# Two items of a mixture-of-experts pass: all full-array matmuls in one run, row numbers copied by VectorE, narrower gathered rows

## The chip, the cores and the metric

The kernel runs on one core of a Trainium2 chip. The metric is the device time of one execution in microseconds (us). The kernel before takes 329.46 us, the median of three runs (329.03 to 329.47). The engines are named as in the profile: PE (TensorE, matmul), PEld (its weight loads), DVE (VectorE), ACT (ScalarE), POOL (GpSimd), SP (SyncE, here a queue for DMAs).

## The reference, cut to what matters

A small vision tower: 576 tokens (16 images, 36 patches each) of 192 features pass through a patch embedding, a quantized attention with 12 heads and a mixture of experts. The change lies in the last part:

```
logits = z @ Wg.T; sig = sigmoid(logits)              # 128 experts
topk_idx = top_k(sig + e_bias, 6); topk_w = 2.5 * sig[topk_idx] / sum
token_buf, w_buf = tokens and weights of each expert, at most CAP = 192 slots
xb = z[token_buf]                                      # [E, CAP, 192]
g, u = split(xb @ W_gate_up, 2)                        # 464 + 464 columns
yb = (silu(g) * u) @ W_down * w_buf                    # [E, CAP, 192]
routed[token_buf] += yb
out = h + routed + (silu(z @ Wsg) * (z @ Wsu)) @ Wsd
```

Everything here is float32.

## The kernel before, in words

First come embedding, attention, normalization and routing (up to about 155 us of the profile), then the shared expert, which computes while the lists of the routed experts are made, and then a loop over *passes*. With these inputs there are 13 passes: 12 turns of a hardware loop on each engine (`Fori(0, more)`) and a last one written out behind it. At the end the sums are read back, added to the shared result and stored.

A pass works on two items of 128 rows each. Item 0, "upper" (`j = 0`, semaphores `_even`), holds 128 tokens of a big expert. Item 1, "lower" (`j = 1`, `_odd`), holds in its rows 0 to 63 the rest of the same big expert and in rows 64 to 127 the tokens of a small expert. For each item:

- POOL copies the item's row numbers from the list `rows_at` to a column of `at` (`take`, L525) and gathers 128 rows of `z_rows` from memory to `xt` by an indirect DMA (L530). A row has 192 features, the last 64 of them once more, and 128 weights of experts: 384 columns.
- PE turns the rows (`turn_x`, L1070: two transposes of 128 columns to PSUM bank 4, which give features 0 to 127, and features 128 to 191 twice, in partitions 0 to 63 and 64 to 127). ACT copies both to `xT` (`turned_rows`, L761) and takes each row's weight to `cur` (L777, L781, L782).
- PE computes gate and up. The features 0 to 127 are a product over all rows of the array. The 64 last features of gate and of up are two products over half the array's rows each, which run beside one another: gate in rows 0 to 63 and up in rows 64 to 127. Their weights are the small tensor `b_low` (copied by ACT, L765) and a third of `s_gu`. The lower item's two halves are besides two halves of the array's columns, since each has weights of its own.
- ACT applies silu (`gated`, L769), DVE multiplies by up and by the weight (`product`, L1541), PE turns the result (`turn_inner`, L1126), DVE copies it (`turned_inner`, L1545), PE multiplies by the down weights (`upper_down` L1136, `lower_down` L1142 and L1143), DVE copies the result to `yrow` (`out_of`, L1549), and POOL adds the rows to sums in memory by an indirect DMA (`add_upper` L535, `add_lower` L540), again with numbers that it has copied itself.

DVE also makes the lists three passes ahead: `hot_of_big` (L1505) and `hot_of_small` (L1510) compare places, PE sums them (`ids`, L1064), and DVE writes `rows_at` (L1515, L1520, L1521). SP loads the weights: big ones two passes deep (`b_gu`, `b_d`), small ones in single buffers (`s_gu`, `s_d`): `s_gu` may be loaded when the lower item's up product is done (`u_done[1]`), `s_d` when its down product is done (`yy_done`).

A float32 matmul takes two instructions in the records (`x2`), a transpose one. The *form* of the array is the cut of a matmul in rows and columns: 128*128 for the full one, 64*128 for halves of the rows, 128*64 for halves of the columns, 64*64 for quarters. A record such as "116*64" names rows and columns of the weights; 116 rows need all rows of the array, so this one is of form 128*64. PE's order in one turn, by forms (Rows 3 show it in time):

1. `turn_inner(0)`: full
2. `lower_product`: 128*64, then 64*64, then 128*64
3. `turn_x(0)` of the next pass, `upper_down`, `turn_inner(1)`, first matmul of the next `upper_product`: full
4. its 64-feature products: 64*128
5. its last matmul, `turn_x(1)`, `ids`: full
6. `lower_down`: 128*64

These are eight changes of form a pass. The order on each engine is that in which the code is written; semaphores alone tie the engines together.

## Time and profile before

| what | value |
|---|---|
| median of 3 runs | 329.46 us |
| profiled execution, its own time | 329.48 us |
| its span (first to last instruction) | 327.6 us |
| PE busy | 254.0 us, 78% |
| DVE busy | 172.0 us, 53% |
| POOL busy | 131.0 us, 40% |
| ACT busy | 108.5 us, 33% |
| chain that ended last | PE 62%, DVE 15%, issue 7%, DMA 5%, POOL 5% |

The profile is of one execution. Its span is 1.9 us shorter than its time, and its time is that of the median within 0.02 us, so a difference in the span is taken as a difference in the time. A start in the rows is in us from the start of the span. The chain of work that ended last is followed back from the last instruction, at each step to what released it or to the instruction before it on its engine; the length of a piece in it is the time that it added, while the timeline gives an instruction's whole duration, which for pipelined matmuls is longer. The turns of the loop lie between 181 and 304 us.

### The profile page before, as it was taken

The numbers are of one execution on the slowest core, as the hardware profiler recorded it, in microseconds if no ns is written. First come the engines' busy times: TensorE is split into PE (matmuls) and PEld (weight loads), VectorE is DVE, ScalarE is ACT, GpSimd is POOL, SyncE is SP. The second block draws the span as 40 slices with busy tenths as digits, with TensorE's granted clock in tenths as the row PEclk, the third lists the DMA queues.
The fourth block names the chain that finished last, engine by engine and source line by source line (L and its number), as shares of the span: only waits on it lengthen the run. The fifth ranks groups of instructions, "written<-read, shape, count | busy, mean of one in ns | idle before, by whom it ended". The sixth has DMA issues, their size and how long they took to land.

```text
span 327.6 us, 5723 instructions
## 1 busy us (share of the span) xinstructions
PE 254.0 (78%) x1639; PEld 151.1 (46%) x1639; DVE 172.0 (53%) x423; ACT 108.5 (33%) x239; POOL 131.0 (40%) x154
## 2 busy tenths in 40 slices
PE   4998951030728639999999999999999999999800
PEld 1784631030615414466557554645556455565500
DVE  0066489935635886763500456554556555656414
ACT  0044359823344423434325231332313223133100
POOL 8100000290300040225523266666666666666540
PEclk9999985555556978999999999999999999999985
DMA  7940000000000014302920378998889878778435
GB/s 246 316 171 0 1 0 1 0 2 0 0 0 2 0 41 129 95 0 51 367 74 12 134 212 270 277 280 239 261 253 283 273 237 248 244 252 282 119 76 166
DMA packets 20107, 45.96 MB, mean 140 GB/s; under 512 B 3751, under 2 KB 10292, under 8 KB 20094
## 3 DMA queue, kind: packets, MB, share of 16 engines
q1 hardware_dynamic: 13392, 38.27, 34.6%
q0 software_dynamic: 6032, 7.01, 9.5%
q10 hardware_dynamic: 670, 0.53, 0.6%
q8 instruction: 6, 0.10, 0.1%
q14 instruction: 7, 0.06, 0.1%
HBM read 42.83 MB, written 5.43 MB: 147 GB/s over the span
## 4 chain that ended last, share of the span: by engine, by line
PE 62%; DVE 15%; issue 7%; DMA 5%; POOL 5%; ACT 3%; SPq 1%; ACTq 0%; POOLq 0%; DVEq 0%
PE ps L1142 5%; PE ps L861 4%; PE ps L1136 4%; PE ps L1126 4%; PE ps L1106 4%; PE ps L1108 4%; PE ps L1113 3%; PE ps L1120 3%; PE ps L1116 3%; PE ps L1027 3%; PE ps L1102 3%; PE ps L891 2%; PE ps L995 2%; PE ps L1070 2%; PE ps L991 2%
## 5 line engine op out<-in xcount | busy, mean ns | idle before, releaser
L530 POOL DMA_INDIRECT xt<-z_rows,at x28 | 36.7, 1309 | 21.0 <-POOL at L525 20.2
L769 ACT ACTIVATE silu_g<-ps 128x464 f32<-128x464 f32 x26 | 14.5, 558 | 66.9 <-PE ps L1118 45.2
L474 POOL PARTITION_ALL_REDUCE gm<-am x10 | 4.6, 464 | 79.0 <-DVE am L1432 13.8
L1541 DVE SCALAR_TENSOR_TENSOR inner<-ps,cur,silu_g 128x464 f32<-128x464 f32 x26 | 18.2, 701 | 32.4 <-PE ps L1108 20.2
L1549 DVE COPY yrow<-ps 128x192 f32<-128x192 f32 x26 | 9.3, 358 | 31.9 <-DMA sums_low<-yrow,at 12.9
L525 POOL COPY at<-rows_at 128x1 int32 (+1 forms) x54 | 21.3, 395 | 11.7 <-ACT cur L777 9.4
L535 POOL DMA_INDIRECT sums_up<-yrow,at x13 | 20.9, 1606 | 11.0 <-ACT cur L782 5.9
L540 POOL DMA_INDIRECT sums_low<-yrow,at x13 | 20.8, 1598 | 10.5 <-POOL at L525 10.1
L851 PE MATMUL ps<-idle 128*128 128x512 bf16 x61 | 18.6, 468 | 8.2 <-DVEq L1435 7.0
L518 POOL TENSOR_TENSOR sh_i<-sh_g,sh_u 128x464 f32<-128x464 f32 x9 | 10.5, 1170 | 35.4 <-ACT sh_u L744 25.1
L1505 DVE TENSOR_TENSOR one_hot<-place,slot_b 96x1152 bf16<-96x1152 bf16 x15 | 20.2, 1348 | 1.7 <-issue 1.7
L1545 DVE COPY innerT<-ps 116x512 f32<-116x512 f32 x26 | 17.9, 690 | 4.5 <-PE ps L1126 3.5
L1142 PE MATMUL ps<-b_d,innerT 116*64 x104 | 19.7, 332 | 0.8 <-DVE innerT L1545 0.8
L1143 PE MATMUL ps<-s_d,innerT 116*64 116x192 f32 x104 | 19.7, 332 | 0.0
L1136 PE MATMUL ps<-b_d,innerT 116*128 x104 | 19.2, 327 | 0.0
L913 PE MATMUL ps<-ident_b,v_rep 96*108 96x96 bf16 x32 | 3.2, 293 | 19.9 <-POOL v_rep L486 19.9
L861 PE MATMUL ps<-cw,xp 128*96 128x192 f32 x72 | 15.1, 366 | 3.7 <-DMA xp<-in_patches 3.7
L1136 PEld LDWEIGHTS ps<-b_d,innerT 116*128 116x128 f32 x104 | 16.6, 190 | 0.7 <-issue 0.7
L1126 PE MATMUL ps<-cst,inner 128*116 128x128 f32 x104 | 16.3, 279 | 0.0
L861 PEld LDWEIGHTS ps<-cw,xp 128*96 128x96 f32 x72 | 12.6, 182 | 6.4 <-issue 6.1
L851 PEld LDWEIGHTS ps<-idle 128*128 128x128 bf16 x61 | 6.8, 116 | 17.9 <-DVEq L1435 7.3
L1142 PEld LDWEIGHTS ps<-b_d,innerT 116*64 116x64 f32 x104 | 13.2, 136 | 2.6 <-issue 1.0
(256 smaller groups left out, 602.2 us busy)
## 6 DMA issues: line engine op xcount, KB each, us to landing
b_gu<-in_w_gate_up SPq DMA_DIRECT2D x14, 696.0 KB
s_gu<-in_w_gate_up SPq DMA_DIRECT2D x13, 696.0 KB, 4.6
b_d<-in_w_down SPq DMA_DIRECT2D x14, 384.0 KB
s_d<-in_w_down SPq DMA_DIRECT2D x13, 384.0 KB, 3.3
xp<-in_patches SPq DMA_DIRECT2D x6, 288.0 KB, 9.4
sh_gu<-in_ws_gu SPq DMA_DIRECT2D x2, 696.0 KB, 11.0
sums_low<-zrow POOLq DMA_DIRECT2D x1, 1008.0 KB
sh_d<-in_ws_down SPq DMA_DIRECT2D x2, 384.0 KB, 12.7
```

The costliest lines, as they stand in the source:

```text
L525: pool.tensor_copy(at[:, j:j + 1], rows_at[:, bass.ds(column, 1), which:which + 1].rearrange("p a b -> p (a b)")).then_inc(at_ready[j], 1)
L530: pool.indirect_dma_start(xt[:, j, :], None, z_rows[:, :], bass.IndirectOffsetOnAxis(at[:, j:j + 1], 0), bounds_check=last_x, oob_is_err=F ...
L535: pool.indirect_dma_start(sums_up[:, :], bass.IndirectOffsetOnAxis(at[:, 2:3], 0), yrow[:, 0, :], None, bounds_check=last_up, oob_is_err=F ...
L540: pool.indirect_dma_start(sums_low[:, :], bass.IndirectOffsetOnAxis(at[:, 3:4], 0), yrow[:, 1, :], None, bounds_check=last_low, oob_is_err ...
L851: pe.matmul(ps[:, bank, :], idle[:, 0:128], idle[:, :], start=True, stop=True)
L861: pe.matmul(dst, xp[:, t, c, :], cw[:, c, :], start=(c == 0), stop=False)
L1126: mm = pe.transpose(ps[0:DOWN_ROWS, 2, c * ROWS:(c + 1) * ROWS], inner[:, c * DOWN_ROWS:(c + 1) * DOWN_ROWS], ident)
L1136: mm = pe.matmul(ps[:, 3, 0:D], innerT[:, c, :], big_down(slot, c), start=(c == 0), stop=(c == DOWN_PARTS - 1))
L1142: pe.matmul(ps[0:REST, 3, 0:D], innerT[:, c, 0:REST], big_down(slot, c), start=(c == 0), stop=(c == DOWN_PARTS - 1))
L1143: mm = pe.matmul(ps[REST:ROWS, 3, 0:D], innerT[:, c, REST:ROWS], s_d[0:DOWN_ROWS, c, :], start=(c == 0), stop=(c == DOWN_PARTS - 1))
L1505: dve.tensor_tensor(one_hot[:, :, 0:CAP], place[:, :, bass.ds(big, 1)].to_broadcast([TT, NT, CAP]), slot_b[:, :].unsqueeze(1).to_broadcast ...
L1541: dve.scalar_tensor_tensor(inner[:], ps[:, 1, 0:INNER], cur[:, j:j + 1], silu_g[:], ALU.mult, ALU.mult).then_inc(inner_ready[j], 1)
```

## The change

PE's loop body is put in another order, in which the full-array work stands together and the gate and up products of the *next* pass's lower item move into the turn of the loop as well: one turn now ends with the 64*128, 64*64 and 128*64 products of the next pass and `lower_down` of this one. Since both items' products are then in PSUM at once, gate and up of the lower item get banks 5 and 7, and `xT`, `silu_g`, `inner` and `innerT` become double. The lower item's 64-feature products stand ahead of its other ones.

POOL no longer copies row numbers: DVE does (`take`, after's L1533), at four places of its loop, and POOL waits for it. Gathered rows have 320 columns: the 64 last features are there once. `turn_x` turns them once (64 partitions of PSUM), and ACT copies them twice, to partitions 0 to 63 and 64 to 127 (three ACTIVATEs in place of one). DVE's order is changed to match: lists first, then the copies of item 0, then those of item 1, and both products next to each other.
On PE, the stretch of the loop of the kernel before from the turned first product to the first down product (L1126 is `turn_inner(0)`, L1113 to L1121 `lower_product`, L1070 `turn_x(0)`, L1136 `upper_down`):

```order
L1126 MATMUL ps<-cst,inner 116x128 x4
L1167 REGISTER_ALU
L1113 ISA
L1113 MATMUL ps<-b_gu,xT 64x464
L1114 MATMUL ps<-s_gu,xT 64x464
L1116 MATMUL ps<-b_low,xT 64x464 x2
L1118 MATMUL ps<-s_gu,xT 64x464 x2
L1120 ISA
L1120 MATMUL ps<-b_gu,xT 64x464
L1121 MATMUL ps<-s_gu,xT 64x464
L1194 ISA
L1070 MATMUL ps<-cst,xt 128x128 x2
```

Here two full stretches enclose the three forms of the lower item. In the changed kernel these products stand at the end of the turn, straight ahead of the down product that has the same form as the last of them (L1119 is `turn_inner(1)`, L1100 `upper_last`, L1108 to L1113 `lower_product`, L1135 and L1136 `lower_down`):

```order
L1119 MATMUL ps<-cst,inner 116x128 x4
L1100 MATMUL ps<-b_low,xT 128x464 x2
L1108 MATMUL ps<-b_low,xT 64x464 x2
L1110 MATMUL ps<-s_gu,xT 64x464 x2
L1112 MATMUL ps<-b_gu,xT 64x464
L1113 MATMUL ps<-s_gu,xT 64x464
L1112 MATMUL ps<-b_gu,xT 64x464
L1113 MATMUL ps<-s_gu,xT 64x464
L1135 MATMUL ps<-b_d,innerT 64x192
L1136 MATMUL ps<-s_d,innerT 64x192
```

Four changes of form are left: into 64*128, into 64*64, into 128*64, and back to full at the start of the next turn.

On PE, the start of the changed loop (L1062 and L1063 are `turn_x(0)`, L1057 `ids`, L1119 `turn_inner(0)`, L1095 the new `upper_first`):

```order
L1062 MATMUL ps<-cst,xt 128x128
L1063 MATMUL ps<-cst,xt 64x128
L1185 ISA
L1186 REGISTER_ALU
L1057 MATMUL ps<-ids_b,one_hot 128x3 x12
L1119 MATMUL ps<-cst,inner 116x128 x4
L1095 ISA
L1095 MATMUL ps<-b_gu,xT 128x464
L1095 ISA
L1095 MATMUL ps<-b_gu,xT 128x464
```

Between the turning of `xt` and the first product that needs the turned rows stand `ids` and one `turn_inner`; in the kernel before `upper_down` and a `turn_inner` stood there.

On POOL, one turn of the loop before (L530 gather, L535 and L540 sums) and then the same of the changed kernel:

```order
L525 COPY at<-rows_at 128x1
L530 DMA xt<-z_rows,at 128x384
L594 ISA
L525 ISA
L525 COPY at<-rows_at 128x1
L535 DMA sums_up<-yrow,at 672x192
```

```order
L524 DMA xt<-z_rows,at 128x320
L586 ISA
L529 DMA sums_up<-yrow,at 672x192
L524 DMA xt<-z_rows,at 128x320
L534 DMA sums_low<-yrow,at 1344x192
```

The copies are gone from POOL; they stand on DVE.

The diff, cut to its core:

```diff
+GATE_BANKS, UP_BANKS = (0, 5), (1, 7)
-XCOLS = XWIDE + E
+XCOLS = D + E
-        xT = moe("xT", [128, 2, ROWS])
+        xT = moe("xT", [128, 2, 2, ROWS])
...
@@ POOL
                 for j in range(2):
 
-                    pool.wait_ge(listed, after)
+                    pool.wait_ge(at_ready[j], after)
                     pool.wait_ge(x_loaded[j], landed_x)
                     pool.wait_ge(xT_done[j], soon)
                     pool.wait_ge(noted[j], soon)
-                    pool.sem_inc(pool_passed, 1)
-                    take(j, soon, after)
...
-            take(2, more, passes)
-            pool.wait_ge(lower_added, 16 * passes)
-            pool.sem_inc(pool_passed, 1)
-            take(3, more, passes)
+            pool.wait_ge(at_ready[2], passes)
             pool.wait_ge(y_ready[0], passes)
             pool.sem_inc(pool_passed, 1)
             add_upper()
+            pool.wait_ge(lower_added, 16 * passes)
+            pool.sem_inc(pool_passed, 1)
+            pool.wait_ge(at_ready[3], passes)
             pool.wait_ge(y_ready[1], passes + 1)
...
@@ ACT
-                act.activation(xT[:, :, :], ps[:, 4, 0:2 * ROWS].rearrange("p (a c) -> p a c", a=2), ACT.Copy).then_inc(xT_ready[j], 1)
+                act.activation(xT[:, j, 0, :], ps[:, 4, 0:ROWS], ACT.Copy)
+                for up in range(2):
+                    ins = act.activation(xT[up * LOWER_D:(up + 1) * LOWER_D, j, 1, :], ps[0:LOWER_D, 4, ROWS:2 * ROWS], ACT.Copy)
+                ins.then_inc(xT_ready[j], 1)
...
@@ ACT, loop
+                big, small = expert(i + 1), expert(i + (RANKS + 1))
+                act.wait_ge(xT_done[0], soon)
+                turned_rows(0)
+                act.wait_ge(x_loaded[0], 16 * soon)
+                act.wait_ge(inner_ready[0], now)
+                act.sem_inc(act_passed, 1)
+                note_upper(big)
+                act.wait_ge(big_gu_loaded, 16 * soon)
                 act.wait_ge(g_done[1], now)
                 act.sem_inc(act_passed, 1)
                 lower_rows((i + 1) % RING)
                 act.wait_ge(xT_done[1], soon)
                 turned_rows(1)
...
+                act.wait_ge(g_done[0], soon)
+                gated(0)
+                act.wait_ge(g_done[1], soon)
+                gated(1)
...
@@ PE
-                for kc in range(2):
-                    mm = pe.transpose(ps[:, 4, kc * ROWS:(kc + 1) * ROWS], xt[:, j, kc * UPPER_D:(kc + 1) * UPPER_D], ident)
-                mm.then_inc(xT_done[j], 1)
+                pe.transpose(ps[:, 4, 0:ROWS], xt[:, j, 0:UPPER_D], ident)
+                pe.transpose(ps[0:LOWER_D, 4, ROWS:2 * ROWS], xt[:, j, UPPER_D:D], ident).then_inc(xT_done[j], 1)
...
+            def upper_first(slot):
+                for up in range(2):
+                    pe.matmul(ps[:, (GATE_BANKS, UP_BANKS)[up][0], 0:INNER], xT[:, 0, 0, :], big_upper(slot, up), start=True, stop=False)
+
+            def upper_last():
+                for up in range(2):
+                    mm = pe.matmul(ps[:, (GATE_BANKS, UP_BANKS)[up][0], 0:INNER], xT[lower_d(up), 0, 1, :], b_low[lower_d(up), :], start=False, stop=True)
+                    mm.then_inc((g_done, u_done)[up][0], 1)
...
@@ PE, loop
                 pe.wait_ge(x_loaded[0], 16 * soon)
+                pe.wait_ge(xT_ready[1], now)
...
                 turn_x(0)
                 pe.wait_ge(one_hot_ready, 2 * i + 8)
                 pe.wait_ge(listed, i + 3)
                 pe.sem_inc(pe_passed, 1)
                 ids()
+                pe.wait_ge(inner_ready[0], now)
...
+                turn_inner(0)
+
+                pe.wait_ge(big_gu_loaded, 16 * soon)
+                pe.wait_ge(xT_ready[0], soon)
+                pe.wait_ge(silu_ready[0], now)
...
+                upper_first(other)
+                down_of_upper(slot, now)
+                pe.wait_ge(x_loaded[1], 16 * soon)
...
+                turn_x(1)
+                pe.wait_ge(inner_ready[1], now)
...
+                turn_inner(1)
+
+                pe.wait_ge(b_low_ready, soon)
...
+                upper_last()
+                pe.wait_ge(small_gu_loaded, 16 * soon)
+                pe.wait_ge(xT_ready[1], soon)
+                pe.wait_ge(silu_ready[1], now)
...
+                lower_product(other)
                 down_of_lower(slot, now)
...
@@ DVE, loop
                 dve.wait_ge(ids_done, i + 4)
                 found_rows()
                 dve.wait_ge(found_ready, i + 4)
                 list_rows(i + AHEAD)
+                dve.wait_ge(listed, i + 3)
+                dve.wait_ge(x_loaded[0], 16 * soon)
+                take(0, soon)
                 dve.wait_ge(iT_done[0], now)
                 turned_inner(0)
+                hot_of_small(expert(i + (RANKS + AHEAD + 1)))
+                big_ahead = expert(i + (AHEAD + 1))
                 dve.wait_ge(upper_added, 16 * now)
+                take(2, i)
                 dve.wait_ge(yy_done, 2 * i + 1)
                 out_of(0)
                 dve.wait_ge(iT_done[1], now)
                 turned_inner(1)
+                dve.wait_ge(x_loaded[1], 16 * soon)
+                take(1, soon)
                 hot_of_big(big_ahead)
+                for j in range(2):
+                    product_of(j, soon)
                 dve.wait_ge(lower_added, 16 * now)
+                take(3, i)
                 dve.wait_ge(yy_done, 2 * i + 2)
                 out_of(1)
```

## Rows read from the trace of the kernel before

**Rows 1.** Windows, two passes: length, busy PE, PEld, DVE, ACT, POOL, PEclk, DMA, GB/s.

```profile
202.10:212.30 10.20, 10.20 (x75) 5.58 (x73) 5.71 (x11) 2.96 (x8) 6.88 (x9) 1.00 0.86 262
212.30:222.80 10.50, 10.33 (x75) 5.51 (x73) 5.70 (x11) 2.96 (x8) 7.18 (x9) 1.00 0.88 262
```

**Rows 2.** Timeline of POOL, half a pass: start, us, instruction, [idle before].

```profile
280.59 1.59 POOL L530 DMA_INDIRECT xt<-z_rows,at  x1 [0.82 <-POOL at L525]
...
283.23 1.60 POOL L535 DMA_INDIRECT sums_up<-yrow,at  x1 [0.85 <-ACT cur L782]
...
285.84 1.14 POOL L530 DMA_INDIRECT xt<-z_rows,at  x1 [0.81 <-POOL at L525]
```

**Rows 3.** Chain that ended last, one pass: start, us added, what.

```profile
205.56 0.37 PE ps L1070 x2
205.93 1.30 PE ps L1136 x8
207.23 0.44 PE ps L1126 x4
207.67 0.78 PE ps L1102 x2
208.45 0.98 PE ps L1106 x4
209.43 0.97 PE ps L1108 x2
210.40 0.22 PE ps L1070 x2
210.62 0.28 PE ps L1064 x12
210.91 0.31 PE ps L1142
...
212.36 0.58 PE ps L1126 x4
212.94 0.53 PE ps L1113
...
213.48 0.38 PE ps L1113
...
215.74 0.37 PE ps L1070 x2
```

**Rows 4.** Timeline of ACT ahead of the loop.

```profile
174.06 0.38 ACT L761 ACTIVATE xT<-ps 128x256 f32<-128x256 f32 x1 [0.58 <-PE ps L1070]
174.34 0.58 ACT L765 ACTIVATE b_low<-b_gu 128x464 f32<-128x464 f32 x1
175.36 0.33 ACT L757 ACTIVATE sh_y<-ps 128x192 f32<-128x192 f32 x1 [0.44 <-PE ps L1027]
```

**Rows 5.** Timeline of the last pass behind the loop.

```profile
309.65 0.69 DVE L1545 COPY innerT<-ps 116x512 f32<-116x512 f32 x1
...
310.45 0.35 PE L1142 MATMUL ps<-b_d,innerT 116*64 x1 [0.83 <-DVE innerT L1545]
...
312.01 0.36 DVE L1549 COPY yrow<-ps 128x192 f32<-128x192 f32 x1 [1.66 <-PE ps L1143]
...
314.21 1.55 POOL L540 DMA_INDIRECT sums_low<-yrow,at  x1 [0.31 <-issue]
```

**Rows 6.** Chain that ended last, the two sums and the reading back.

```profile
308.32 2.76 DMA sums_low<-yrow,at
...
312.32 3.46 DMA sums_up<-yrow,at
...
317.26 0.43 SPq L437
```

**Rows 7.** Groups of ACT's instructions, 191.6 to 304.3 us: busy, mean ns, idle before.

```profile
L777 ACT ACTIVATE cur<-xt 128x1 f32 x11 | 2.2, 203 | 12.4 <-issue 12.4
```

**Rows 8.** DMA issues: count, KB each, median us to landing.

```profile
s_gu<-in_w_gate_up SPq DMA_DIRECT2D x13, 696.0 KB, 4.6
```

More of the change, by code:

```diff
@@ L520, in _ @@
             last_x, last_up, last_low = pool.to_reg(TOKENS), pool.to_reg(TOKENS), pool.to_reg(2 * SUM_ROWS - 1)
-            def take(j, column, turn):
-                which = (0, 1, 0, 2)[j]
-                pool.tensor_copy(at[:, j:j + 1], rows_at[:, bass.ds(column, 1), which:which + 1].rearrange("p a b -> p (a b)")).then_inc(at_ready[j], 1)
-                pool.wait_ge(at_ready[j], turn)
             def rows_of_item(j):
@@ L571, in _ @@
                 pool.wait_ge(noted[j], 1)
-                take(j, 1, 2)
+                pool.wait_ge(at_ready[j], 2)
                 rows_of_item(j)
@@ L595, in _ @@
                         pool.sem_inc(pool_passed, 1)
-                        take(2, i, now)
+                        pool.wait_ge(at_ready[2], now)
                         pool.wait_ge(y_ready[0], now)
@@ L602, in _ @@
                         pool.sem_inc(pool_passed, 1)
-                        take(3, i, now)
+                        pool.wait_ge(at_ready[3], now)
                         pool.wait_ge(y_ready[1], soon)
@@ L833, in _ @@
                 act.wait_ge(x_loaded[1], 16 * soon)
+                act.wait_ge(inner_ready[1], now)
                 act.sem_inc(act_passed, 1)
                 note_lower(big, small)
-            act.wait_ge(g_done[1], passes)
-            act.wait_ge(inner_ready[0], passes)
-            gated(1)
+                act.wait_ge(g_done[0], soon)
+                gated(0)
+                act.wait_ge(g_done[1], soon)
+                gated(1)
             act.wait_ge(last_added, 2)
@@ L1115, in lower_product @@
                 for up in range(2):
-                    pe.matmul(ps[some[0], up, 0:INNER], xT[lower_d(up), 1, some[0]], b_low[lower_d(up), :], start=(up == 1), stop=(up == 0))
+                    pe.matmul(ps[some[0], banks[up], 0:INNER], xT[lower_d(up), 1, 1, some[0]], b_low[lower_d(up), :], start=True, stop=False)
                 for up in range(2):
-                    mm = pe.matmul(ps[some[1], up, 0:INNER], xT[lower_d(up), 1, some[1]], s_gu[lower_d(up), 2 * INNER:THIRDS], start=(up == 1), stop=(up == 0))
@@ L1135, in upper_down @@
                 for c in range(DOWN_PARTS):
-                    mm = pe.matmul(ps[:, 3, 0:D], innerT[:, c, :], big_down(slot, c), start=(c == 0), stop=(c == DOWN_PARTS - 1))
+                    mm = pe.matmul(ps[:, 3, 0:D], innerT[:, 0, c, :], big_down(slot, c), start=(c == 0), stop=(c == DOWN_PARTS - 1))
                 mm.then_inc(yy_done, 1)
@@ L1191, in _ @@
                 slot, other = i % RING, (i + 1) % RING
[L1193 removed]
                 pe.wait_ge(x_loaded[0], 16 * soon)
+                pe.wait_ge(xT_ready[1], now)
+                pe.sem_inc(pe_passed, 1)
                 turn_x(0)
[L1196 to L1205 removed]
                 pe.wait_ge(one_hot_ready, 2 * i + 8)
@@ L1521, in list_rows, with take @@
                 dve.tensor_scalar(column_of[:, 2:3], found[:, 1:2], cst[:, C_INDEX + 2:C_INDEX + 3], cst[:, C_INDEX + 3:C_INDEX + 4], ALU.add, ALU.min).then_inc(listed, 1)
+            def take(j, column):
+                which = (0, 1, 0, 2)[j]
+                dve.tensor_copy(at[:, j:j + 1], rows_at[:, bass.ds(column, 1), which:which + 1].rearrange("p a b -> p (a b)")).then_inc(at_ready[j], 1)
             dve.wait_ge(tables_ready, 1)
@@ L1539, in product, with product_of @@
             def product(j):
-                dve.scalar_tensor_tensor(inner[:], ps[:, 1, 0:INNER], cur[:, j:j + 1], silu_g[:], ALU.mult, ALU.mult).then_inc(inner_ready[j], 1)
+                dve.scalar_tensor_tensor(inner[:, j, :], ps[:, UP_BANKS[j], 0:INNER], cur[:, j:j + 1], silu_g[:, j, :], ALU.mult, ALU.mult).then_inc(inner_ready[j], 1)
             def turned_inner(j):
-                dve.tensor_copy(innerT[:, :, :], ps[0:DOWN_ROWS, 2, 0:DOWN_PARTS * ROWS].rearrange("p (a c) -> p a c", c=ROWS)).then_inc(iT_ready[j], 1)
+                dve.tensor_copy(innerT[:, j, :, :], ps[0:DOWN_ROWS, 2, 0:DOWN_PARTS * ROWS].rearrange("p (a c) -> p a c", c=ROWS)).then_inc(iT_ready[j], 1)
             def out_of(j):
                 dve.tensor_copy(yrow[:, j, :], ps[:, 3, 0:D]).then_inc(y_ready[j], 1)
-            dve.wait_ge(u_done[0], 1)
-            dve.wait_ge(silu_ready[0], 1)
-            dve.wait_ge(noted[0], 1)
-            product(0)
+            hot_of_big(expert(AHEAD))
+            hot_of_small(expert(RANKS + AHEAD))
+            def product_of(j, turn):
+                dve.wait_ge(u_done[j], turn)
+                dve.wait_ge(silu_ready[j], turn)
+                dve.wait_ge(noted[j], turn)
+                product(j)
+            dve.wait_ge(listed, AHEAD)
+            for j in range(2):
+                dve.wait_ge(x_loaded[j], 16)
+                take(j, 1)
+            for j in range(2):
+                product_of(j, 1)
             dve.wait_ge(sh_y_ready, SHARED_TILES + 1)
@@ L1592, in _ @@
             turned_inner(0)
-            dve.wait_ge(u_done[1], passes)
-            dve.wait_ge(silu_ready[1], passes)
-            dve.wait_ge(noted[1], passes)
-            product(1)
             dve.wait_ge(upper_added, 16 * passes)
+            take(2, more)
             dve.wait_ge(yy_done, 2 * more + 1)
@@ L1602, in _ @@
             dve.wait_ge(lower_added, 16 * passes)
+            take(3, more)
             dve.wait_ge(yy_done, 2 * passes)
```

125 lines of the change are left out of this document (47 added, 78 removed).

## The prediction

> **What bounds the kernel now.** I looked first at the windows. In two passes of the loop PE is busy for the whole of one (10.20 of 10.20 us, clock 1.00) and for all but 0.17 us of the other [rows 1]. So the loop, 12 turns, goes at PE's speed. The chain of waits says the same: from one `turn_x(0)` (L1070) to the next, 205.56 to 215.74, is 10.18 us, and every piece is PE's [rows 3]. The reader is to see that equal work has two prices there. The four transposes L1126 add 0.44 inside a full-array stretch and 0.58 behind a product in column halves. L1102 adds 0.78, L1108, the same matmul in another bank, 0.97. The first part of L1113 adds 0.53, the second 0.38. L1070 adds 0.22 or 0.37. The first L1142 adds 0.31, where L1136, of the same 192 columns, adds 1.30 / 8 = 0.16. The dear ones are each the first of another array form: about 0.15, and 0.20 where 128 columns of weights have to be loaded.
>
> POOL is nearly as full. From the gather at 280.59 to the gather at 285.84 is 5.25 us, two of them are a pass, and between gather (1.59) and add (1.60) lies 283.23 - 282.18 = 1.05 us for a copy of 128 numbers and the wait for it [rows 2]. The windows show POOL busy 6.88 of 10.20 without those waits [rows 1]. If PE alone got faster, POOL would hold the pass near 10.1 us.
>
> **The change, PE.** I add a turn in the new order from the pieces of [rows 3]: `turn_x(0)` behind a form change 0.37; `ids` 0.28; `turn_inner(0)` 0.44; `upper_first`, two matmuls of two parts, 4 x 0.39 = 1.56; `upper_down` 1.30; `turn_x(1)` 0.22; `turn_inner(1)` 0.44; `upper_last` in form 64*128 0.98; lower 64*64 products 0.53 + 0.38 + 0.02 = 0.93; first pair of 128*64 products 0.93; second pair, now without a change, 4 parts by two beside each other, 0.78; `lower_down` without a change 8 x 0.163 = 1.30. The sum is 9.53. The same sum for the old order, with eight changes, is 10.16, against 10.18 measured. So PE's own gain is 0.64 us a pass.
>
> The narrow transpose has 64 columns of weights. I take it at the price of the wide one, 0.11, with no change of form, since its encoded masks are the full array's. The rows show no transpose of 64 columns: its bounds are 0.05 (half the columns) and 0.11 + 0.11 for a two-part one, and 0.15 for each change of form on either side.
>
> **What is late next.** `upper_first` needs `xT`. Before, 1.30 + 0.44 of PE's work lay between turning and use; now it is `ids` and `turn_inner`, 0.28 + 0.44 = 0.72. ACT's part gets longer. A copy of 256 columns takes 0.38 and the next one starts 0.28 after it, a copy of 192 columns takes 0.33 [rows 4]. That is 0.8 ns a column, so a copy of 128 columns takes about 0.28 and the next follows 0.18 later. The three copies take 0.18 + 0.18 + 0.28 = 0.64. Time from the start of the turn: `turn_x(0)` done at 0.37, copies from 0.41 to 1.05, then 0.11 as between the end of DVE's copy at 310.34 and PE's matmul at 310.45 [rows 5], and about 0.1 for the register instruction that carries this wait: 1.26 to 1.3. PE would be ready at 1.09. So a new wait of about 0.2 a pass; I take 0.22, bounds 0 and 0.45. The pass becomes 9.75.
>
> Other waits, in the same time. DVE must give `innerT` of item 0 by 1.30 + 1.56 = 2.9. `ids` ends at 0.65, then come `found` and the lists (about 0.7, as before), a copy of row numbers (0.2), and the copy L1545 of 0.69 [rows 5]: 2.4 to 2.8. It fits, barely. `inner` of item 0: `upper_last` ends at 5.8, silu and product end by 8.2, needed at 10.4. `inner` of item 1: gate done at 7.8, product at 9.4, needed at 14.1. ACT loads two table values a turn, 12.4 / 11 = 1.13 us of sequencer time [rows 7]; they now stand behind `gated(1)`, which is issued at 7.8, and are needed at 10.1: hidden. DVE's four new copies cost nothing: its busy share is 5.71 of 10.20 [rows 1].
>
> POOL loses four copies and four waits of 0.8 to 1.05, some 4 us a pass [rows 2]. Its turn is then 6 to 7 us, so it no longer bounds anything; gathers and adds are issued soon after they may be.
>
> **The sum**, against the profiled span of 327.6 (time 329.48, median 329.46, so one baseline). (a) Twelve turns: 10.18 to 9.75, -5.2. (b) Two passes before were 0.3 longer than the rest, as one shows [rows 1], with 0.17 us of PE idle and POOL busy to the brim. I read that as lateness passed on from POOL, which goes: 2 x 0.3 = -0.6. (c) Outside the loop three changes of form fewer, -0.5; but in the last pass the copy of `innerT` of item 0 was hidden under the lower products and now stands alone like the one of item 1, whose wait was 0.83 [rows 5]: +0.9. Together +0.4. (d) Behind the last `out_of(1)`, done at 312.01 + 0.36 = 312.37, the add was issued at 314.21 only [rows 5]: POOL had first waited for an older add (2.76 from 308.32), copied numbers and issued the upper add [rows 6]. Now both number copies are ahead and the upper add is out 3 us earlier: -1.8. An add takes 2.76 to 3.46 to land, and the reads of those sums began at 317.26, which is 3.05 after issue [rows 6]; I add 0.1 for a landing that nothing hides now. (d) is -1.7. Sum: -5.2 - 0.6 + 0.4 - 1.7 = -7.1. The span is 320.5, the time 322.4. With no wait for `xT` it is 319.8, with 0.45 a pass 325.2.
>
> **The rivals.**
>
> *The loop stalls more than 0.22 a pass, on ACT or DVE.* Two margins above are of 0.1 to 0.5. If a pass is 10.05, the time is 322.4 + 12 x 0.30 = 326.0. For it: short margins on two engines; against it: each was computed with the dearer numbers.
>
> *The narrow transpose is not of the full form.* Then each `turn_x` has a change into 128*64 and one out of it: four more a pass, 0.60, eight in all as before, and PE gains nothing: 10.13 to 10.2 a pass, time about 328.2. If the transpose also takes two parts like a plain float32 matmul, 2 x 0.11 more make it 10.35, with the `xT` wait 10.40: 12 x 0.22 = +2.6, outside the loop +0.8, less the 1.9 of (b) to (d), +1.5: 331.0, slower. It is slower from a pass of 10.33 on. For it speaks that 64 output partitions are what every 128*64 product has; against it the encoded masks.
> The Trainium skill ("TensorEngine Tiling (Array Packing)", Restrictions) says that tiling by columns switches off the transpose mode for float32 inputs. By that rule the second of these times would hold if the transpose were tiled; no row of the kernel before shows such a transpose.
>
> *Weights come late.* All four loads of a turn are now issued within 1.5 us, `s_gu` first. DMA is already at 0.86 to 0.88 [rows 1]. `s_gu` lands 4.6 us after its issue [rows 8]. Its window was 7.4 us (from the end of the lower products to the next ones, 10.18 - 3 x 0.93) and becomes 9.75 + 5.8 - 8.7 = 6.9. If the four transfers are served in turn instead of in order, `s_gu` lands with the last, 8 us after issue: a pass of 10.75, +12 x 1.0: 334.4. Against it: `b_gu` was issued 0.7 us behind it before, and 4.6 us is too short for both to have shared.
>
> **How the numbers follow.** Forecast 0.63. More stall, still faster 0.20. Narrow transpose: 0.03 for the 328.2, 0.05 for the slower one. Late weights 0.05. The drains are saved nowhere, for a reason that I don't see, and the wait for `xT` comes on top: 10.16 + 0.22 = 10.38 a pass, 12 x 0.20 less 1.9, 330.0: 0.04, half of it slower. What this kernel's measurement can tell is about 0.2%, 0.7 us. Faster 0.63 + 0.20 + 0.03 = 0.86, slower 0.05 + 0.05 + 0.02 = 0.12, same 0.02. The range is the forecast with its bounds, 319.8 to 325.2, widened to take in most of the second case and something for an error in (d): 319.3 to 327.6.
>
> **What would show it.** In the profile after: the second pair of 128*64 products and the first down product without an extra 0.15, right; L1063 and L1057 without one, the masks decide. Turns 9.75 us apart; less, and ACT's copies are quicker than I think. A wait of PE at L1095 for `xT`, 0.2. POOL idle for 3 us a pass, waiting for DVE. The last lower add issued within 0.1 us of `yrow`. I am wrong if PE waits at L1129 for `innerT` or at L1108 to L1113 for `s_gu`, if L1063 has two records or a record named 128*64 with a gap on both sides, or if turns are over 10.2 apart.

## The result: 12% slower

The changed kernel took 372.6 us (median of 4 runs, 367.0 to 374.8), where the kernel before took 329.3. The ratio is 1.122, 95% interval 1.109 to 1.135. It leaves out the two slow runs, 374.8 and the profiled one with 373.3, which are over 1.5% above the fastest, and so compares 369.4, the middle of 367.0 and 371.9. The prediction was 322.4 us with a range of 319.3 to 327.6. It is wrong in sign and by 50 us. The profiled run's span is 371.1, 43.5 more than the 327.6 before.

From the page of the changed kernel: two rows of the slices (busy share of PE, granted clock, both in tenths), then the chain that ended last by engine, and the loads of `s_gu` (count, KB each, median us to landing).

```profile
span 371.1 us, 5760 instructions
...
PE   4998820217392989999998779779779788788730
...
PEclk9898965555578889999999887898898798899985
...
PE 44%; DMA 19%; DVE 14%; issue 9%; SPq 6%; ACT 3%; POOL 3%; ACTq 0%; POOLq 0%; DVEq 0%
...
s_gu<-in_w_gate_up SPq DMA_DIRECT2D x13, 696.0 KB, 5.0
```

The reader is to see three things. In the loop (from about slice 20 on) PE's digit is no longer 9 throughout: two of three slices show a 7 or an 8. PEclk falls with it. And the chain holds DMA for 19% and SP's queue for 6% of the span, where it held 5% and 1% before. The landing of `s_gu` itself is hardly longer: 5.0 us in the median, against 4.6 [rows 8].

Windows of the changed kernel, each from one `turn_x(0)` to the next (length, busy PE, PEld, DVE, ACT, POOL, clock, DMA, GB/s), the counterpart of [rows 1]:

```profile
186.24:196.99 10.75, 9.85 (x75) 5.82 (x73) 6.47 (x15) 3.85 (x13) 3.72 (x3) 1.00 0.54 169
196.99:211.61 14.62, 11.50 (x74) 6.11 (x73) 6.16 (x15) 3.60 (x12) 5.26 (x4) 0.88 0.61 183
211.61:227.24 15.63, 12.90 (x74) 6.70 (x73) 6.16 (x15) 3.60 (x12) 5.26 (x4) 0.78 0.56 170
227.24:241.01 13.77, 11.61 (x75) 6.48 (x73) 6.16 (x15) 3.60 (x12) 5.26 (x4) 0.88 0.62 192
```

From the second turn (196.99) to the twelfth (338.86) it is 141.87 / 10 = 14.19 us a turn, where 10.18 was measured before and 9.75 predicted. Ten times that difference of 4.0 is 40 of the 43.5 us. DMA is busy for 0.56 to 0.62 of a turn instead of 0.86, so the transfers aren't what is short. POOL's part fell, as predicted: 6.88 to 5.26 us busy a pass. The waits, 185 to 344 us (total, times, longest), name the place:

```profile
PE ps L1108 <- DMA s_gu<-in_w_gate_up: 22.5, 10, 2.9
```

L1108 is the first matmul of `lower_product`. The chain of waits of one turn shows what stands ahead of it: start, us added, what.

```profile
227.15 0.16 PE ps L1135
...
227.54 0.34 SPq L399
...
228.11 0.34 SPq L390
...
229.03 0.28 SPq L381
...
229.72 0.27 SPq L381
...
230.49 4.74 DMA s_gu<-in_w_gate_up
235.24 0.14 issue
235.37 0.61 PE ps L1108 x2
```

This is read from the top. The lower down products end at 227.3. Only then does SP, at once, issue `s_d` (L399) and `b_d` (L390), go round its loop, load two table values (L381), and at 230.49 issue `s_gu`. The buffer `s_gu` had been free since the lower products had read it, at 225.4, 1.9 us before the down products ended. SP had not been able to look: its queue works in order, and ahead of `wait u_done` stood `wait yy_done`. The kernel before had the same code in SP. But there PE ran `lower_down` of an item ahead of `lower_product` of the next, so `yy_done` came before `u_done`, and SP was never held. The new order of PE turns the two round, while SP's order stayed.

So a turn is a circle: end of `lower_down` to issue of `s_gu` 3.25, landing 4.74, 0.14, `lower_product` and `lower_down`. For the two last the engine needs 0.94 + 1.60 + 1.41 = 3.95 at the full clock (pieces of the fastest kernel, shown further down), which would make a turn of about 12.1. But they run behind PE's wait, and there the clock falls in most turns. PE in that turn: start, us, matmul, [idle before]:

```profile
232.42 1.05 PE L1100 MATMUL ps<-b_low,xT 64*128 64x464 f32 x4
...
235.37 0.61 PE L1108 MATMUL ps<-b_low,xT 64*64 64x464 f32 x2 [1.90 <-DMA s_gu<-in_w_gate_up]
...
236.77 0.98 PE L1112 MATMUL ps<-b_gu,xT 128*64 x1
...
237.54 0.98 PE L1112 MATMUL ps<-b_gu,xT 128*64 x1
...
239.09 0.52 PE L1135 MATMUL ps<-b_d,innerT 116*64 x1
...
239.41 0.52 PE L1135 MATMUL ps<-b_d,innerT 116*64 x1
```

The parts of L1112 follow each other by 0.77 instead of 0.38 (L1113 in [rows 3]), those of L1135 by 0.32 instead of 0.16: the low level of the clock, 1.2 instead of 2.4 GHz. In this turn the clock fell 1.4 us behind the wait and was low for 3.3 us, and the two steps took 241.01 - 235.37 = 5.64; in the one before it was low from the first product on, for 6 us, and they took 227.24 - 220.31 = 6.93. Of the ten turns seven have a clock of 0.88, two of 0.78 or 0.79, and the last one of 1.00, with a wait as long as in this one:

```profile
326.76:338.86 12.10, 9.91 (x74) 5.85 (x73) 6.16 (x15) 3.60 (x12) 5.26 (x4) 1.00 0.65 201
...
334.91 0.61 PE L1108 MATMUL ps<-b_low,xT 64*64 64x464 f32 x2 [1.92 <-DMA s_gu<-in_w_gate_up]
```

Its 12.10 us are the circle without the clock's part.

### The profile page after: what moved, and what is told of

It reads as the page before. It is cut to its first block, busy times and chain, and to the rows that moved or that the text cites. A ratio compares the mean times of both kernels' runs of the same rounds, so it can differ in the third digit from the quotient of the medians.

```text
span 371.1 us, 5760 instructions
## 1 busy us (share of the span) xinstructions
PE 270.4 (73%) x1639; PEld 161.1 (43%) x1639; DVE 179.0 (48%) x479; ACT 116.9 (32%) x291; POOL 111.3 (30%) x100
## 4 chain that ended last, share of the span: by engine, by line
PE 44%; DMA 19%; DVE 14%; issue 9%; SPq 6%; ACT 3%; POOL 3%; ACTq 0%; POOLq 0%; DVEq 0%
DMA s_gu<-in_w_gate_up 15%; PE ps L1112 9%; PE ps L1135 5%; PE ps L1108 4%; PE ps L854 3%; PE ps L1020 3%; SPq L381 3%; PE ps L884 3%; DMA pos<-in_pos_table 3%; PE ps L988 2%; PE ps L984 2%; PE ps L987 2%; PE ps L1009 1%; SPq L390 1%; SPq L399 1%
## 5 line engine op out<-in xcount | busy, mean ns | idle before, releaser
L534 POOL DMA_INDIRECT sums_low<-yrow,at x13 | 20.6, 1582 | 75.2 <-DVE yrow L1565 75.2
L524 POOL DMA_INDIRECT xt<-z_rows,at x28 | 30.0, 1071 | 17.9 <-ACT cur L772 10.1
L1112 PE MATMUL ps<-b_gu,xT 128*64 (+1 forms) x52 | 35.0, 814 | 0.0
L1113 PE MATMUL ps<-s_gu,xT 128*64 128x464 f32 x52 | 35.0, 814 | 0.0
L1108 PE MATMUL ps<-b_low,xT 64*64 64x464 f32 x52 | 16.4, 709 | 24.0 <-DMA s_gu<-in_w_gate_up 24.0
L764 ACT ACTIVATE silu_g<-ps 128x464 f32<-128x464 f32 x26 | 14.5, 558 | 58.2 <-PE ps L1113 55.0
L753 ACT ACTIVATE xT<-ps 128x128 f32<-128x128 f32 x26 | 7.2, 277 | 65.0 <-PE ps L1063 65.0
L1095 PE MATMUL ps<-b_gu,xT 128*128 (+1 forms) x52 | 23.5, 575 | 3.8 <-issue 3.8
L1135 PE MATMUL ps<-b_d,innerT 116*64 x104 | 21.4, 353 | 0.8 <-DVE innerT L1561 0.8
L1135 PEld LDWEIGHTS ps<-b_d,innerT 116*64 116x64 f32 x104 | 16.1, 156 | 13.3 <-issue 11.0
L1136 PE MATMUL ps<-s_d,innerT 116*64 116x192 f32 x104 | 21.4, 353 | 0.0
L1112 PEld LDWEIGHTS ps<-b_gu,xT 128*64 128x64 f32 x52 | 8.3, 184 | 24.0 <-issue 24.0
```

Source lines behind the costliest of these rows:

```text
L524: pool.indirect_dma_start(xt[:, j, :], None, z_rows[:, :], bass.IndirectOffsetOnAxis(at[:, j:j + 1], 0), bounds_check=last_x, oob_is_err=F ...
L534: pool.indirect_dma_start(sums_low[:, :], bass.IndirectOffsetOnAxis(at[:, 3:4], 0), yrow[:, 1, :], None, bounds_check=last_low, oob_is_err ...
L1095: pe.matmul(ps[:, (GATE_BANKS, UP_BANKS)[up][0], 0:INNER], xT[:, 0, 0, :], big_upper(slot, up), start=True, stop=False)
L1108: pe.matmul(ps[some[0], banks[up], 0:INNER], xT[lower_d(up), 1, 1, some[0]], b_low[lower_d(up), :], start=True, stop=False)
L1112: pe.matmul(ps[some[0], banks[up], 0:INNER], xT[:, 1, 0, some[0]], big_upper(slot, up), start=False, stop=True)
L1113: mm = pe.matmul(ps[some[1], banks[up], 0:INNER], xT[:, 1, 0, some[1]], s_gu[:, up * INNER:(up + 1) * INNER], start=False, stop=True)
```

## The experiments

**SP's queue in another order.** In SP's loop the two gate-up loads are moved one item ahead, so that `s_gu` is asked for first (the diffs here are shortened, and their comments are added):

```diff
+            sp.wait_ge(u_done[1], 1)
+            load_small_gu(next_small)
+            sp.wait_ge(big_gu_loaded, 32)
+            load_big_gu(next_big, 0)
             with sp.Fori(0, more) as i:
-                sp.wait_ge(u_done[1], i + 1)
-                load_small_gu(small)
-                sp.wait_ge(big_gu_loaded, 16 * (i + 2))
-                load_big_gu(big, slot)
+                sp.wait_ge(u_done[1], i + 2)
+                load_small_gu(small_gu)                       # item i + 2
+                sp.wait_ge(big_gu_loaded, 16 * (i + 3))
+                load_big_gu(far_gu, other)                    # item i + 3
                 sp.wait_ge(yy_done, 2 * (i + 1))
                 load_small_d(small)
                 ...
                 load_big_d(big, slot)
```

> The changed kernel with another order of SyncE's loads: the gate-up weights of the small expert's next item are asked for as soon as its buffer is free (u_done of the lower half), and only then does the queue wait for the down products (yy_done); the loads of the down weights follow. To keep the counts whole, one gate-up load of each buffer that nothing uses is added at the end. Theory 1 (the queue's order): in the changed kernel SyncE stands at its wait for yy_done while the buffer s_gu is already free, so the load is issued 3.1 us after the lower down products, lands 4.7 to 5.3 us later, and TensorE waits 2.5 to 2.9 us for it in each turn and then runs at a lower clock. With the new order the load has a window of about 7.1 us, and needs 0.2 + 4.7: a turn of about 9.8 us, TensorE's waits for s_gu gone, the granted clock 1.00 through the loop, and a time of 321 to 326 us. Theory 2 (the four weight loads are bunched and the DMA engines are what is short): the loads stay as close together as before, s_gu lands 7 us or more after its issue, the turn stays at 12 us or more, the time at 350 or above.

Measured: 334.2 us, ratio to the kernel before 1.011 (1.001 to 1.020). Of a loss of 12.2% only 1.1% is left, by the order of the same loads. SP's queue in one turn, and the window of a turn:

```profile
205.26 0.35 SPq L395 DMA_DIRECT2D s_gu<-in_w_gate_up  x1
206.03 0.34 SPq L385 DMA_DIRECT2D b_gu<-in_w_gate_up  x1
206.64 0.34 SPq L399 DMA_DIRECT2D s_d<-in_w_down  x1
207.31 0.34 SPq L390 DMA_DIRECT2D b_d<-in_w_down  x1
...
206.29:216.41 10.12, 9.86 (x75) 5.83 (x73) 6.16 (x15) 3.60 (x12) 5.27 (x4) 1.00 0.83 264
```

`s_gu` is issued 1.0 us before `turn_x(0)` (206.29). All four loads now do stand within 2.1 us, and PE waits for none of them in the loop; the clock is 1.00. Theory 2 (bunched transfers) falls. But theory 1 falls short as well: a turn is 10.12, not 9.8, and the time isn't within 321 to 326. Two things are left over. One is the turn, 0.3 us too long, which is taken up further down ("The turned features told early"). The other is at the end, where the two loads that nothing uses stood ahead of the last down weights (start, us, instruction):

```profile
307.93 0.34 SPq L399 DMA_DIRECT2D s_d<-in_w_down  x1
...
315.65 0.35 PE L1143 MATMUL ps<-b_d,innerT 116*64 x1 [4.43 <-DMA s_d<-in_w_down]
```

**Idle products.** The changed kernel, and ahead of the wait for `s_gu`:

```diff
                 upper_last()
+                pe.wait_ge(listed, i + 4)
+                keep_busy(8, 6)                               # eight matmuls of 128 x 512, read by nobody
                 pe.wait_ge(small_gu_loaded, 16 * soon)
```

> The changed kernel with eight idle products of 128 x 512 ahead of TensorE's wait for the small gate-up weights, so that the engine is busy while it would wait. Nothing is taken from the path of the load. Theory 1 with the clock as a part of the loss: the load still sets the turn (3.1 + 4.75 + 0.14), but what follows it runs at the full clock: the lower product 2.64 instead of about 5.1 us and the lower down product 1.30 instead of 1.92 us, so a turn of 12.0 to 12.3 us instead of 13.8, and a time of 348 to 356 us. Theory 3 (the low clock is only what a wait makes of it and costs nothing, since the load has the whole chain): 370 to 374 us, as the changed kernel.

Measured: 358.0 us, ratio to the kernel before 1.083 (1.073 to 1.093). The clock was 1.00 in each of six windows of 12 us between 190 and 262. A turn is (323.34 - 198.95) / 10 = 12.44 instead of 14.19. The load was late as before (it lands after 4.9 us in the median, and after 6 in this turn):

```profile
239.86 0.34 SPq L395 DMA_DIRECT2D s_gu<-in_w_gate_up  x1
...
243.00 1.67 PE L844 MATMUL ps<-idle 128*128 128x512 bf16 x7 [0.16 <-issue]
...
245.87 0.61 PE L1108 MATMUL ps<-b_low,xT 64*64 64x464 f32 x2 [1.19 <-DMA s_gu<-in_w_gate_up]
```

So doing more work made the kernel faster, by 14.4 us between the two profiled runs (373.3 and 358.9) and by 11.4 between the medians that the ratios compare (369.4 and 358.0), and theory 3 falls: a wait costs its own length and then, in most turns, the work that runs behind it at the lower clock. Of the 4.07 us that a turn loses against the mended queue (14.19 and 10.12), 1.75 are the clock's. That is rather too little than too much, as the idle products cost something themselves: the first turn, which has no wait for `s_gu` without them (10.75 above), is 12.57 with them, and in the turn from 224.66 to 236.61 PE doesn't wait for `s_gu` at all. The range of 348 to 356 was missed by 2 us.

**Gathered rows of 320 columns alone**, in the kernel before:

```diff
-XCOLS = XWIDE + E
+XCOLS = D + E
...
-                act.activation(xT[:, :, :], ps[:, 4, 0:2 * ROWS]..., ACT.Copy).then_inc(xT_ready[j], 1)
+                act.activation(xT[:, 0, :], ps[:, 4, 0:ROWS], ACT.Copy)
+                for up in range(2):
+                    ins = act.activation(xT[up * LOWER_D:(up + 1) * LOWER_D, 1, :], ps[0:LOWER_D, 4, ROWS:2 * ROWS], ACT.Copy)
+                ins.then_inc(xT_ready[j], 1)
```

> The kernel before with one part of the change alone: gathered rows of 320 columns, the second transpose of 64 columns, and ScalarE writing the last 64 turned features twice (three copies in place of one). Theory 1: this part takes and gives next to nothing, since TensorE waits for xT nowhere on its path and the narrow transpose pays no change of form: 328.6 to 330.0 us. Rival (the narrow transpose is a change of form, or the two added copies of ScalarE delay the silu of each pass): 331 to 335 us.

Measured: 329.0 us, ratio 0.998 (0.994 to 1.002), a turn of (297.94 - 196.15) / 10 = 10.18. As theory 1 said, in the old order this part gives and takes next to nothing. One thing is new: the two longer passes of the kernel before aren't there (eleven turns, 185.97 to 297.94, are 10.18 each).

**Row numbers copied by DVE alone**, with the last upper add ahead of the wait for the lower one, in the kernel before:

```diff
-                    take(j, soon, after)                      # POOL
+                    pool.wait_ge(at_ready[j], after)
...
+                take(2, i)                                    # DVE, four such a turn
...
-            take(3, more, passes)
             pool.wait_ge(y_ready[0], passes)
             add_upper()
+            pool.wait_ge(lower_added, 16 * passes)
+            pool.wait_ge(at_ready[3], passes)
```

> The kernel before with another part of the change alone: VectorE, not GpSimd, copies the row numbers that the gathers and adds use, and in the last pass the upper add goes ahead of the wait for the lower one. Theory 1: the tail is shorter by the 1.7 us that the prediction gave it (the last add issued earlier), the loop as before: 327 to 328 us. Rival (VectorE's copies stand in its path ahead of the products, or the adds now collide with weight loads): 329.5 to 333 us.

Measured: 329.4 us where the kernel before had 330.4, ratio 0.998 (0.994 to 1.002): neither theory's range was hit. The trace gives two small gains. The two longer passes are gone: eleven turns, 186.22 to 298.20, are 10.180 each, where those of the kernel before are (297.43 - 184.77) / 11 = 10.242, so 0.7 us. They went with the narrower gathers too, so either way of giving POOL less to do removes them. In the tail it is 0.6, not 1.7 (start, us added, what, in the chain):

```profile
312.78 0.37 DVE yrow L1550
313.19 0.51 issue
313.69 0.22 POOLq L141
313.92 3.50 DMA sums_low<-yrow,at
317.44 0.36 SPq L437
```

From the end of the last `yrow` to the reading back it is 317.44 - 313.15 = 4.29; before it was 317.26 - 312.37 = 4.89 [rows 5, 6].

**Without the idle loads.** As the first experiment, but the last turn of SP's loop stands apart and loads down weights alone:

```diff
-            with sp.Fori(0, more) as i:
+            with sp.Fori(0, more - 1) as i:
                 ...
+            last_small, last_big = expert(more + RANKS), expert(more + 1)
+            sp.wait_ge(yy_done, 2 * more)
+            load_small_d(last_small)
+            sp.wait_ge(big_d_loaded, 16 * passes)
+            load_big_d(last_big, last_slot)
```

> The kernel with SyncE's queue in the other order, without the two gate-up loads that nothing uses and that it issued in the last turn, ahead of the down weights of the last item (the last turn of the loop stands apart and loads down weights alone). Theory 1: in the last pass of that kernel TensorE waited 4.43 us for s_d, which was issued at 307.93 behind the two idle loads and landed at 315.6; with no load ahead of it s_d lands some 4.5 to 5 us after its issue, so the last lower down products start 2.7 to 3.3 us earlier; turns stay at 10.13 us. Time 330.9 to 331.6, where that kernel had 334.15: within 1 us of the kernel before. Theory 2 (s_d is late for another reason, as the down weights of the other buffer): 333.5 us or more.

Measured: 329.4 us, ratio to the kernel before 0.999 (0.996 to 1.002), 1.5 us below the range that theory 1 gave; turns of (295.08 - 193.88) / 10 = 10.12. The last lower down products wait for `innerT` (0.83) and for no weights. So this is the changed kernel with its fault in SP mended, and it is as fast as the kernel before, no faster. Half of the array's changes of form are gone, and the time shows nothing of it.

**The turned features told early.** `upper_first` reads only the first 128 turned features, and those are ready after the first of ACT's three copies. To the kernel without idle loads comes this edit (and, not shown, a last load of `b_d` that nothing uses is left out):

```diff
-                act.activation(xT[:, j, 0, :], ps[:, 4, 0:ROWS], ACT.Copy)
+                act.activation(xT[:, j, 0, :], ps[:, 4, 0:ROWS], ACT.Copy).then_inc(xT_first[j], 1)
...
-                pe.wait_ge(xT_ready[0], soon)                 # ahead of upper_first
+                pe.wait_ge(xT_first[0], soon)
...
+                pe.wait_ge(xT_ready[0], soon)                 # ahead of turn_x(1)
```

> As the kernel without the idle loads, and in addition ScalarE tells TensorE of the first of its three copies of turned features (the first 128 features, all that upper_first reads) as soon as that copy is done, not after the third one; the turning of the second half waits for the third copy instead, which is long done by then. The last load of b_d, which nothing uses, is left out as well. Theory 1 (what ate the four saved changes of form is the wait for xT): a turn was 10.13 us of which about 0.55 is that wait and the start behind it; the signal comes 0.44 us earlier, so a turn of 9.65 to 9.75 us and a time of 325 to 327 us, below the kernel before by 1 to 1.6%. Theory 2 (the equal length of the two turns, 10.13 and 10.18, has another cause: VectorE's copy of innerT, or the weights, take the place of the wait): a turn of 10.0 us or more, a time of 329.5 us or more.

Measured: 324.2 us (6 runs), ratio to the kernel before 0.982 (0.979 to 0.985), turns of (293.78 - 196.71) / 10 = 9.71. This beats both kernels, the one before by 1.8% (1.5 to 2.1). One turn of PE (start, us, matmul), the answer to [rows 3]:

```profile
235.71 0.33 PE L1075 MATMUL ps<-cst,xt 128*128 128x128 f32 x1
...
235.98 0.45 PE L1070 MATMUL ps<-ids_b,one_hot 96*128 96x3 bf16 x12
...
236.29 0.63 PE L1132 MATMUL ps<-cst,inner 128*116 128x128 f32 x4
...
236.75 1.81 PE L1108 MATMUL ps<-b_gu,xT 128*128 x4
...
238.40 1.47 PE L1142 MATMUL ps<-b_d,innerT 116*128 x8
...
239.71 0.27 PE L1075 MATMUL ps<-cst,xt 128*128 128x128 f32 x1
...
239.93 0.60 PE L1132 MATMUL ps<-cst,inner 128*116 128x128 f32 x4
...
240.46 1.05 PE L1113 MATMUL ps<-b_low,xT 64*128 64x464 f32 x4
...
241.44 0.61 PE L1121 MATMUL ps<-b_low,xT 64*64 64x464 f32 x2
...
242.38 0.60 PE L1125 MATMUL ps<-b_gu,xT 128*64 x1
...
243.20 0.55 PE L1125 MATMUL ps<-b_gu,xT 128*64 x1
...
243.98 0.33 PE L1148 MATMUL ps<-b_d,innerT 116*64 x1
...
245.39 0.33 PE L1075 MATMUL ps<-cst,xt 128*128 128x128 f32 x1
```

There is no idle entry left. The distances of the starts are the pieces that the prediction added up: 0.27, 0.31, 0.46, 1.65, 1.31, 0.22, 0.53, 0.98, 0.94, 0.82, 0.78, 1.41, together 9.68. (One of the ten turns is 9.97 long, with 0.22 us of waiting for a gather, which makes the mean 9.71.)

**Wide rows in the new order.** As the kernel without idle loads, but with rows of 384 columns, a second transpose of 128 columns and one copy of ACT:

```diff
-                act.activation(xT[:, j, 0, :], ps[:, 4, 0:ROWS], ACT.Copy)
-                for up in range(2):
-                    ins = act.activation(xT[up * LOWER_D:(up + 1) * LOWER_D, j, 1, :], ps[0:LOWER_D, 4, ROWS:2 * ROWS], ACT.Copy)
-                ins.then_inc(xT_ready[j], 1)
+                act.activation(xT[:, j, :, :], ps[:, 4, 0:2 * ROWS]..., ACT.Copy).then_inc(xT_ready[j], 1)
```

> As the kernel without the idle loads, but with gathered rows of 384 columns, the second transpose of 128 columns and one copy of ScalarE for both halves of the turned features, as in the kernel before: the new order of TensorE without that part of the change. Theory 1 (the wait for xT ate the gain, and the three copies are most of it): one copy of 0.38 us ends 0.34 us earlier than three, so a turn of 9.75 to 9.85 us and a time of 326 to 328 us. Theory 2 (the copies aren't on the path, or the wider gathers come late): a turn of 10.05 us or more, a time of 330 us or more.

Measured: 327.5 us, ratio 0.989 (0.983 to 0.996), turns of (295.01 - 197.09) / 10 = 9.79. The part of the change that was neutral in the old order costs 0.33 us a turn in the new one, since the copies now stand on the path.

**Told early, with SP's queue as in the change.** The changed kernel with the edit of `xT_first` shown above, and nothing else.

> The changed kernel as it is, SyncE's queue included, with one thing added: TensorE is told of the turned features after ScalarE's first copy. Theory 1 (the loop's period is the circle of lower down products, SyncE's queue, landing of s_gu, lower products; the wait for xT lies beside it): what starts 0.44 us earlier waits 0.44 us longer for s_gu, the turn stays at 14.2 us, the time at 370 to 375 us. Theory 2 (the wait for xT adds to the turn as in the kernel with the other queue order): 365 to 368 us.

Measured: 376.6 us, ratio 1.148 (1.137 to 1.159); turns of (338.56 - 194.16) / 10 = 14.44. What gained 5.3 us behind a mended queue gains nothing here, as theory 1 said, though the time is 1.6 us above its range: in 190 to 350 us PE waits longer for `s_gu`.

```profile
PE ps L1109 <- DMA s_gu<-in_w_gate_up: 29.7, 11, 3.3
```

It was 24.0 us, 11 times, in the changed kernel. The turn is 0.25 longer than there: of the ten, three have a clock of 0.78 and none of 1.00, where the changed kernel had two and one. Whether the longer waits did that, no run tells apart from scatter.

**Row numbers copied by POOL again**, in the fastest kernel: `take` goes back to POOL, ahead of each gather and add.

```diff
-                    pool.wait_ge(at_ready[j], after)
+                    pool.wait_ge(listed, after)
...
+                    take(j, soon, after)
+                    pool.sem_inc(pool_passed, 1)
                     rows_of_item(j)
```

> The fastest kernel so far (SyncE's queue in the other order, no idle loads, xT told early), with the row numbers copied by GpSimd again, as in the kernel before. It tests the prediction's word that GpSimd would hold a pass near 10.1 us if TensorE alone got faster. Theory 1 (it does: a gather, an add and two copies with their waits are 5.05 us or more each half pass): turns of 10.0 to 10.3 us in place of 9.71, TensorE waiting for gathers or adds, a time of 328 to 332 us. Theory 2 (GpSimd's gathers of 320 columns, 1.04 us instead of 1.59, leave it room): turns of 9.7 to 9.8 us, a time of 324 to 326 us.

Measured: 342.7 us, ratio 1.041 (1.033 to 1.048), where the same kernel with DVE's copies had 324.2 and 0.982: 18.6 us more. Theory 2 falls. Theory 1 had the place right and the size too low by 11 us (start, us, instruction, [idle before]):

```profile
230.40 1.07 POOL L537 DMA_INDIRECT xt<-z_rows,at  x1 [0.82 <-POOL at L543]
...
232.48 0.30 PE L1083 MATMUL ps<-cst,xt 128*128 128x128 f32 x1 [2.28 <-DMA xt<-z_rows,at]
232.51 1.60 POOL L548 DMA_INDIRECT sums_up<-yrow,at  x1 [0.85 <-POOL at L543]
```

Turns begin at 193.84, 203.65, 216.37, 226.04 and 239.77: every second one is long, 12.7 and 13.7 us here and up to 14.5 later, and has such a wait for a gather; ten turns are (311.41 - 193.84) / 10 = 11.76 each. The waits for gathers are 13.4 us in the five long turns, and in four of these the clock is down to 0.88 as well. Why the lateness gathers in every second turn isn't settled.

## Why the prediction was wrong, point by point

**The step that failed** is in the prediction's "Weights come late". It put the issue of `s_gu` at 8.7 us in the turn, right behind the lower products that free the buffer (`u_done`), and so gave the load a window of 6.9 us of which it needs 4.6. It looked for danger in the transfers (four loads within 1.5 us, DMA at 0.86) and never followed SP's queue from wait to wait. That queue stands at `yy_done` at the time, and the issue comes at 230.49 - 227.24 = 3.25 us of the *next* turn. PE was ready for L1108 at 232.42 + 0.98 = 233.40, 2.9 us behind the issue, where the load and the start take 4.74 + 0.14. A wait for `s_gu` at L1108 was among the signs of being wrong that the prediction named, but its only reason for one, four loads served in turn, is refuted by the first experiment: it issues the four within 2.1 us, uses `s_gu` 7.2 us behind its issue (at 212.45) and waits for none. The range held no case in which a queue is blocked by a wait that the new order had moved behind another.

**The clock** was no term of the prediction, as PE's only new wait was one of 0.2 us. Measured by the idle products it is 1.75 us a turn, 11 to 14 us of the whole.

**PE's own work**, (a): predicted 9.53 a turn, measured 9.68 to 9.71. Against its pieces: `turn_x(0)` 0.10 less, the first pair of 128*64 products 0.11 less; `upper_first` 0.09 more, `turn_inner(1)` 0.09, `lower_down` 0.11, the rest 0.07. Fewer changes of form do save time, 10.18 to 9.68 in turns in which PE waits for nothing, so 0.12 for each of the four. `turn_inner(1)` and `lower_down` stand right ahead of a change; that part of its price shows at the end of the piece ahead of it, which my table had missed, would explain the 0.09 and 0.11, but no run tests it.

**The wait for `xT`**, predicted 0.22 with bounds 0 and 0.45: measured 10.12 - 9.71 = 0.41. Each link was a little longer than I had put it. In the changed kernel the copies start 0.47 after `turn_x(0)` and not 0.41, end at 1.19 and not 1.05, and PE starts 0.29 behind them, not 0.21. Here they are, start, us, instruction; with `turn_x(0)` at 227.24 and L1095 at 228.72:

```profile
227.71 0.28 ACT L753 ACTIVATE xT<-ps 128x128 f32<-128x128 f32 x1 [3.23 <-PE ps L1063]
227.89 0.54 ACT L755 ACTIVATE xT<-ps 64x128 f32<-64x128 f32 x2
```

So even without SP's fault a turn is 10.12: of the 0.64 that the order was to save, 0.15 wasn't there and 0.41 went into the wait.

**(b), the two longer passes**: 0.6 predicted, 0.7 measured with DVE's copies alone, and as much with narrow rows alone. Right, the reading that POOL's lateness made them included.

**(c), outside the loop**: +0.4 predicted, not measured by itself. The stand-alone wait for `innerT` of item 0 that it counted on is there (0.98 at L1146, without the idle loads). From the first turning of rows to the end of the span the kernel before takes 327.6 - 173.64 = 153.96 us and the fastest one 324.4 - 176.20 = 148.2, so all terms together give 5.8 less. The prediction's sum is 7.1 with its wait for `xT` and 9.7 without, and the fastest kernel has no such wait.

**POOL** was right in substance: its idle time has grown (it waits 69.8 us for `yrow` at L534 between 185 and 344), and with its copies back it makes PE wait for gathers; at 11.8 a turn rather than 10.1.

**(d), the tail**: 1.7 predicted, 0.6 measured. The add isn't issued within 0.1 us of `yrow` but 0.77 behind it (313.15 to 313.92), of which the chain puts 0.51 to "issue" and 0.22 to the queue. And it takes 3.50 us from its issue to the reading back instead of 3.05.

**The narrow transpose**: L1063 has one record, printed 128*64, and L1057 follows it by 0.11, as L1063 follows L1062 inside a full-array stretch. No change of form, no second part, so both prices of that rival fall; narrow rows alone, at 10.18 a turn, say the same. The Trainium skill ("TensorEngine Tiling (Array Packing)", Restrictions) says that tiling by columns switches off the transpose mode for float32. This trace neither bears that out nor contradicts it, as no run has a transpose in a column-tiled form.

## What to carry to other kernels

When work is moved on one engine, write down for every other queue the order of its waits, and put the times of their signals beside it: a wait that used to be met first may now be met last, and everything behind it in that queue is late, however free its own buffer is. A load's window starts when its queue gets to it, not when its buffer is free. And when a gain is to come from PE alone, look at the first reader behind each transpose: signal what it reads, not the whole. A new wait on PE may cost twice, once for its length and once for the clock behind it.

## What the runs showed of the hardware

- A turn of SP's loop with two table values costs 2.38 us between the issue of `b_d` (228.11) and that of `s_gu` (230.49). In the kernel before it was hidden: `b_d` goes out at 203.07, `s_gu` at 205.75, right behind the lower products.
- Behind idle times of 1.9 to 2.9 us PE's matmuls ran at the low level for 3 to 6 us in nine turns of ten, and behind 1.92 us in the tenth not at all. Products of 1.7 us that nobody reads, put ahead of each wait, win 11 to 14 us in all.
- A transpose with 64 columns of weights costs what one with 128 does, 0.11 us.
- Four changes of the array's form fewer make a turn of PE 0.50 us shorter (10.18 to 9.68), with no wait in either.
